# First batch's normalised tiles transposed on TensorE, weight conversion spread out, down halves in turn, residual adds on VectorE

## Chip, cores and metric

The kernel runs on one Trainium2 chip, as the same program on all 8 cores, each on its own 2 of the 16 batch rows. The metric is the device time in microseconds of the slowest core. The kernel before takes 1938.73 us, the median of 3 runs (1937.98 to 1943.05).

## What is computed

Cut to what matters, per batch row of 2048 tokens of width 1024, with 8 heads and a hidden size of 3072:

```python
xn = layernorm(x)
q = (xn @ Mq).reshape(B, H, C, 64); k = (xn @ Mk).reshape(B, H, C, 64)
v = (xn @ Mv).reshape(B, H, C, 128)
scores = einsum('bhqk,bhck->bhqc', q, k).reshape(B * H, C, C)
att = softmax(scores / 8, axis=1)            # over the query axis
out = einsum('bqhc,bhcd->bqhd', att.reshape(B, C, H, C), v)
x = x + layernorm(out.reshape(B, C, 1024))
h = silu(layernorm(x) @ Wg.T / 127) * (layernorm(x) @ Wu.T / 127)   # Wg, Wu, Wd: int32
x = x + layernorm(h @ Wd.T / 127)
```

## The kernel before

The queries, keys and values of a row are reshaped, not transposed, into heads, so a head's 2048 positions come from 256 tokens; the softmax runs over the query axis, so its sums can be multiplied into the values.

A core's 4096 tokens are 32 tiles of 128 tokens, 4 tiles to a block, 8 blocks. The program has three stages. Every engine executes its own list of instructions in order; `flush` (line 94) writes the five lists and puts the semaphore waits in front of the instructions.

**Ramp** (blocks 0 to 3, which are batch row 0). `ln1` (line 223) takes a tile's statistics on VectorE, a power on GpSimd (line 207, through `ln_stats`), applies them on VectorE (line 211), and turns the tile with a transposing DMA (`flip`, line 74, instruction line 75) into `xnT`. All transposing DMAs, loads and stores go through SyncE's queue (lines 72 and 75). `proj_units` (line 249) gives 16 units for a block, 8 matmuls of 512 columns each: 4 for q, 4 for k, 8 for v. Their results are copied out by VectorE and ScalarE in turn (`evac`, lines 243 and 244), then stored to `qk_d` and `v_d`. `proj_block` (line 550) starts a tile's `ln1` at every fourth unit, for the block that comes next. The q, k and v weights, and from tile 8 on two of the 24 gate and up weight tiles with every second tile (`convert`, line 546), are cast to bf16 by DMAs issued on GpSimd's queue.

**Stage 2** (blocks 4 to 7). The same units for batch row 1, with side work beside each: `s_unit` (line 336, one pair of score matmuls into the PSUM tile `Sp`, then an exponential on ScalarE) and `av_unit` (line 368, 8 matmuls of 128 columns into `Op`). A key tile K has two of each; 16 K make a group G, which is two token tiles. `v_scale` (line 360) divides the values by the softmax sums on VectorE. When a group ends, `ln2` (line 389) copies `Op` out, takes statistics, normalises (line 211), adds the input (line 427, on GpSimd), takes statistics again, normalises and turns the two tiles with transposing DMAs into `x2T`.

**Feed-forward** (8 blocks of 64 units): 48 gate and up units of 8 matmuls (`gate_unit`, `up_unit`) in the PSUM banks F0 and F1, then for each of 4 token tiles j four `down_unit`s of 12 matmuls that fill F0 and F1 in turns, matmul by matmul, then `ln4` (line 494): copies, statistics, normalisation on VectorE, addition on GpSimd, store. Side work for the next batch rows runs beside each unit; `LEAD` (line 27) is by how many K it is ahead of the block, and `beside` (line 593) and `run_side` (line 528) place it: two items a unit, except that the last down unit of a token tile has four and the first none.

Steps that must wait for others are put off by a planner's clock: `later` (line 77) puts a function on a list, `tick` (line 81) advances the clock by the planned cost of the TensorE work just written and runs what is due. So `ln2`'s parts come 2.0, 5.0, 10.5 and 13.5 us of that clock after the group's last matmul.

## Time and profile before

| | us |
|---|---|
| median of 3 runs | 1938.73 |
| the profiled execution, its own time | 1947.15 |
| its span on the slowest core (core 7) | 1945.6 |
| spans of the 8 cores | 1917.5 to 1945.6 |
| TensorE busy | 1708.7 (88%) |
| VectorE / ScalarE / GpSimd busy | 904.5 / 735.3 / 247.4 |

The profile is one execution on the slowest core. Busy times are sums over an engine's instructions; those of matmuls overlap, since they are pipelined, so what TensorE's work is worth is read from the distances in the chain of waits. The granted TensorE clock is a share of 2.4 GHz; its mean over the span is 0.961 on this core.

### The profile page before, as it was taken

Reading aid. Unit: us, or ns where it says so; the run is one execution under the profiler, and the core shown is the slowest. Engines: PE = TensorE matmul, PEld = TensorE weight load, DVE = VectorE, ACT = ScalarE, POOL = GpSimd, SP = SyncE. Lnnn points to the kernel's source line nnn. Section 1 sums busy time; section 2 is a strip of 40 time slices with the busy share of each in tenths; the row PEclk is TensorE's granted clock in tenths of the full one; section 3 lists DMA queues with packets and bytes.
Section 4 is the critical chain, followed back from the end, with each engine's and each line's share of the span. In section 5 each row is a group of like instructions: output and inputs, shape, how many; then the busy total and the mean of one; then the engine's idle time right before and its main releaser. Section 6 shows DMA issues by size and latency. Waiting matters only on the chain.

```text
span 1945.6 us, 31216 instructions; the slowest of 8 cores (1917.5 to 1945.6 us)
## 1 busy us (share of the span) xinstructions
PE 1708.7 (88%) x10752; PEld 797.9 (41%) x10752; DVE 904.5 (46%) x1905; ACT 735.3 (38%) x1329; POOL 247.4 (13%) x223
## 2 busy tenths in 40 slices
PE   0956389796999999999999999999999999999997
PEld 0422144342444444444444444444444444444343
DVE  2523135542454545454545454555455545545432
ACT  0100155352543354345434543454345434541110
POOL 1000000112011201120112011200211021103002
PEclk9977699897999999999999999999999999999999
DMA  9889969959843355335434543354345434551421
GB/s 194 178 166 164 175 162 226 194 165 201 247 159 117 117 184 158 120 122 192 146 116 130 185 154 112 126 187 155 109 128 192 148 108 141 168 152 49 148 97 44
DMA packets 178634, 293.55 MB, mean 151 GB/s; under 512 B 77744, under 2 KB 96176, under 8 KB 178096
## 3 DMA queue, kind: packets, MB, share of 16 engines
q1 hardware_dynamic: 171520, 268.48, 45.4%
q0 software_dynamic: 6960, 23.07, 8.8%
q8 instruction: 90, 1.47, 0.3%
q14 instruction: 64, 0.52, 0.1%
HBM read 260.05 MB, written 50.33 MB: 160 GB/s over the span
## 4 chain that ended last, share of the span: by engine, by line
PE 71%; DVE 10%; SPq 6%; DMA 4%; issue 4%; ACT 2%; POOL 2%; DVEq 0%; POOLq 0%; ACTq 0%
PE F L68 49%; PE Op L68 15%; PE Sp L68 7%; SPq L75 3%; SPq L72 3%; DVE bnB L202 2%; DVE bnB L203 2%; DMA xnT<-xn 2%; ACT E L355 2%; DMA x2T<-x 1%; DVE vt L365 1%; POOL x L427 1%; DVE ssum L362 1%; DVE y L211 1%; DVE th L452 1%
## 5 line engine op out<-in xcount | busy, mean ns | idle before, releaser
L68 PE MATMUL F<-x2T,wgu 128*128 128x512 bf16 x3072 | 735.0, 385 | 45.3 <-DMA wgu<-gu_bf 19.0
L355 ACT ACTIVATE E<-Sp 128x1024 bf16<-128x1024 f32 x512 | 523.4, 1022 | 527.9 <-PE Sp L68 527.7
L68 PEld LDWEIGHTS F<-x2T,wgu 128*128 128x128 bf16 x3072 | 287.7, 99 | 350.2 <-issue 78.9
L68 PE MATMUL F<-wd_sb,hT 128*128 128x512 bf16 x1536 | 346.7, 379 | 4.9 <-ACT y L498 2.6
L68 PE MATMUL Op<-vt,E 128*128 128x128 bf16 x4096 | 318.6, 221 | 17.7 <-DVE vt L365 17.7
L452 DVE SCALAR_TENSOR_TENSOR th<-th,F 128x512 f32<-128x512 f32 x192 | 131.8, 686 | 428.2 <-ACT th L448 427.9
L68 PEld LDWEIGHTS Op<-vt,E 128*128 128x128 bf16 x4096 | 232.1, 98 | 134.2 <-issue 132.1
L448 ACT ACTIVATE th<-F 128x512 f32<-128x512 f32 x192 | 114.6, 597 | 331.9 <-PE F L68 326.0
L68 PE MATMUL Sp<-qk 64*128 64x512 bf16 x1024 | 201.0, 389 | 33.6 <-ACT E L355 29.9
L68 PEld LDWEIGHTS F<-wd_sb,hT 128*128 128x128 bf16 x1536 | 146.1, 98 | 168.4 <-issue 9.1
L365 DVE TENSOR_SCALAR vt<-vt,rsx 128x1024 bf16<-128x1024 bf16 x256 | 179.9, 703 | 45.9 <-DVE rsx L364 45.9
L427 POOL TENSOR_TENSOR x<-x,y 128x1024 f32<-128x1024 f32 x64 | 154.6, 2424 | 62.1 <-DVE ssum L362 26.6
L68 PEld LDWEIGHTS Sp<-qk 64*128 64x128 bf16 x1024 | 50.2, 93 | 240.6 <-issue 239.9
L473 DVE TENSOR_TENSOR hT<-th,F 128x512 bf16<-128x512 f32 x192 | 131.8, 686 | 35.5 <-PE F L68 31.8
L207 POOL TENSOR_TENSOR rsB<-vfB,mhalf 128x1 f32<-128x1 f32 x64 | 40.6, 635 | 670.5 <-DVE vfB L205 670.5
L68 PE MATMUL Op<-xnT,wq 128*128 128x512 bf16 x128 | 36.1, 452 | 87.5 <-DMA xnT<-xn 87.5
L355 ACT ACTIVATION_READ_ACCUMULATOR E<-Sp 128x1 f32 x512 | 101.2, 198 | 0.0
L207 POOL TENSOR_TENSOR rsC<-vfC,mhalf 128x1 f32<-128x1 f32 x32 | 17.5, 547 | 630.4 <-DVE vfC L205 630.4
L362 DVE TENSOR_TENSOR ssum<-accx 128x1 f32<-128x1 f32 x256 | 51.8, 202 | 75.2 <-ACT E L355 75.2
L68 PE MATMUL F<-xnT,wq 128*128 128x512 bf16 x128 | 35.5, 427 | 35.0 <-DMA xnT<-xn 23.3
L500 DVE COPY y<-F 128x512 f32<-128x512 f32 x32 | 22.1, 690 | 94.8 <-PE F L68 94.8
L68 PE MATMUL F<-wv,xnT 128*128 128x512 bf16 x256 | 60.5, 379 | 2.8 <-DVE vst L243 1.5
(55 smaller groups left out, 758.1 us busy)
## 6 DMA issues: line engine op xcount, KB each, us to landing
wgu<-gu_bf SPq DMA_DIRECT2D x192, 512.0 KB, 3.6
vt<-v_d SPq DMA_DIRECT2D x256, 256.0 KB, 3.5
xl<-x SPq DMA_DIRECT2D x32, 512.0 KB, 5.9
x<-x SPq DMA_DIRECT2D x32, 512.0 KB, 5.4
out<-x SPq DMA_DIRECT2D x32, 512.0 KB, 2.9
gu_bf<-gu POOLq DMA_DIRECT2D x12, 1024.0 KB, 14.9
qk<-qk_d SPq DMA_DIRECT2D x16, 768.0 KB, 6.2
v_d<-vst SPq DMA_DIRECT2D x16, 512.0 KB, 7.7
```

The costliest lines, as they stand in the source:

```text
L68: "tensor", lambda t: t.matmul(out, lhsT, rhs, start=start, stop=stop),
L72: return self.put(eng, lambda e: e.dma_start(dst, src), waits, sem, 16)
L75: return self.put("sync", lambda e: e.dma_start_transpose(dst, src), waits, sem, 16)
L202: P.dve(lambda v: v.bn_stats(bn[:, 12 * s:12 * s + 6], src[:, 0:512]), *waits)
L207: return P.pool(lambda g: g.tensor_tensor(rs[:, s:s + 1], vf[:, s:s + 1], mhalf[:, 0:1], AL.pow), t, const_done)
L355: lambda s: s.activation(e[:, 1024 * c:1024 * (c + 1)], Sp[:, :], AF.Exp, scale=0.125, accum_out=accx[:, a:a + 1]), done, av_tok.get(K - 4))
L362: t = P.dve(lambda v: v.tensor_tensor(ssum[:, s:s + 1], accx[:, 2 * s:2 * s + 1], accx[:, 2 * s + 1:2 * s + 2], AL.add), exp_tok[K, 1])
L365: vs_tok[K] = P.dve(lambda v: v.tensor_scalar(v_[:, :], v_[:, :], rsx[:, s:s + 1], None, AL.mult), t, v_tok[K])
L427: return P.pool(lambda g: g.tensor_tensor(xt[:, :], xt[:, :], y[:, :], AL.add), *waits)
L448: tanh = P.act(lambda s: s.activation(t_[:, :], F[0][:, :], AF.Tanh, scale=1.0 / 254.0), done, th_read.get(i - 2), *(ramp_idle if i < 2 el ...
L452: bank_free["F0"] = gated[i] = P.dve(lambda v: v.scalar_tensor_tensor(t_[:, :], t_[:, :], 1.0, F[0][:, :], AL.add, AL.mult), tanh)
L473: lambda v: v.tensor_tensor(dst, t_[:, :], F[1][:, :], AL.mult), done, gated[i],
```

## The change

- **Tiles 0 to 19** (the first batch row and the first block of the second) are turned by 8 TensorE transposes each into a PSUM tile `tp` (which lies where `Sp` comes later) and one ScalarE copy into `xnT`; tiles 20 to 31 keep the transposing DMA. The identity matrix is built at the start from two iotas on GpSimd.
- **Order of the ramp**: the q units of blocks 0 and 1, then their k units, then their v units, then blocks 2 and 3; `qst` and `kst` are doubled. The q, k and v weight DMAs wait for the first tile of x.
- **Conversion**: 5 of the 12 DMAs in the ramp, each after a named unit has run on TensorE, one in each block of stage 2, three after stage 2.
- **Stage 2** starts its side work 5 units late (`QUIET`) and gets 38 K done instead of 36 (`LEAD` 6.0). The first four feed-forward weight tiles are loaded during block 7.
- **Down**: all 24 matmuls of F0, then all 24 of F1; each half is copied and gets its statistics by itself. Two side items at every unit.
- **`ln2` and `ln4`**: `Op` is copied out by halves; the normalisation is a ScalarE activation with scale and shift (a GpSimd instruction makes the shift); the residual addition is on VectorE.

```diff
-LEAD = 4.0
+LEAD = 6.0
+QUIET = 5
...
+    def ln_shift(mv, rs, nb, s, ready):
+        return P.pool(lambda g: g.tensor_scalar(
+            nb[:, s:s + 1], mv[:, 2 * s:2 * s + 1], rs[:, s:s + 1], -1.0, AL.mult, AL.mult), ready)
+
+    def ln_scale(y, rs, nb, s, *waits):
+        return P.act(lambda a: a.activation(y[:, :], y[:, :], AF.Identity, bias=nb[:, s:s + 1],
+                                            scale=rs[:, s:s + 1]), *waits)
+
+    def add_tile(xt, y, *waits):
+        return P.dve(lambda v: v.tensor_tensor(xt[:, :], xt[:, :], y[:, :], AL.add), *waits)
...
-            xn_read[T] = P.flip(dst, xn[T % 3][:, :], q_xnT[4 * (blk % 2) + j],
-                                t, proj_done.get(blk - 2))
+            if blk >= 5:
+                xn_read[T] = xnT_tok[T] = P.flip(dst, xn[T % 3][:, :], q_xnT[4 * (blk % 2) + j], t, over)
+            else:
+                P.later(1.0, lambda: turn(t))
...
+        def turn(t):
+            bank = tp[T % 2]
+            for dt in range(8):
+                first = [t, tp_free.get(T - 2), ident_done] if dt == 0 else ()
+                done = P.put("tensor", lambda e, dt=dt: e.transpose(
+                    bank[:, 128 * dt:128 * (dt + 1)], xn[T % 3][:, 128 * dt:128 * (dt + 1)],
+                    ident[:, :]), first, "c_tensor" if dt == 7 else None)
+            xn_read[T] = done
+            xnT_tok[T] = tp_free[T] = P.act(lambda a: a.copy(dst, bank[:, :]), done, over)
...
+    def unload(G, c, done):
+        lo, hi = 512 * c, 512 * (c + 1)
+        busy = ln2_done.get(G - 1, [None, None])
+        t0 = P.act(lambda a: a.copy(y2[0][:, lo:hi], Op[0][:, lo:hi]), done, busy[0])
+        t1 = P.dve(lambda v: v.tensor_copy(y2[1][:, lo:hi], Op[1][:, lo:hi]), done, busy[1])
+        op_free[G, c] = [t0, t1]
...
+        def scale(d):
+            t = ln_scale(y2[d], rsB, nbB, a + d, shift[d])
+            P.later(1.2, lambda: residual(d, t))
+
+        def residual(d, t):
+            n = 2 * G + d
+            x1_done[d] = add_tile(x1[n % 8], y2[d], t, x1_tok[n])
+            if d:
+                ln2_done[G] = [x1_done[0], x1_done[1]]
+                P.later(0.5, stats3)
...
-        P.later(2.0, stats)
-        P.later(5.0, residual)
-        P.later(10.5, stats3)
-        P.later(13.5, flip)
-
-    def add_tile(xt, y, *waits):
-        return P.pool(lambda g: g.tensor_tensor(xt[:, :], xt[:, :], y[:, :], AL.add), *waits)
+        P.later(1.5, stats)
+        P.later(5.0, lambda: scale(0))
+        P.later(7.0, lambda: scale(1))
...
+        half = part // 2
+        for ht in range(12 * (part % 2), 12 * (part % 2) + 12):
+            first = []
+            if ht == 0:
+                first = [bank_free[f"F{half}"], h_done[NHT * n + NHT - 2], *wd_tok]
+            elif ht == NHT - 1:
+                first = [h_done[NHT * n + NHT - 1]]
...
+    early_ln = {0: 4, 1: 5, 2: 6, 24: 8, 25: 9, 26: 10, 27: 11,
+                32: 12, 34: 13, 36: 14, 38: 15, 48: 16, 50: 17, 52: 18, 54: 19}
+    early_conv = {22: 0, 28: 1, 36: 2, 44: 3, 52: 4}
+    for u, unit in enumerate(first + rest):
+        if u in early_ln:
+            ln1(early_ln[u])
+        if u == 2:
+            ln1(7)
+        unit()
+        if u in early_conv:
+            convert(early_conv[u], ("c_tensor", P.count["c_tensor"]))
+        P.tick(8 * MM)
...
     for blk in range(4, 8):
-        proj_block(blk, narrow, beside_proj)
+        for u, unit in enumerate(proj_units(blk, narrow)):
+            if u % 3 == 0 and u < 12 and blk < 7:
+                ln1(4 * (blk + 1) + u // 3)
+            unit()
+            if u == 8:
+                convert(blk + 1, ("c_tensor", P.count["c_tensor"]))
+            if blk == 7 and u == 4:
+                xl_idle = [xl_free[T] for T in range(28, 32)]
+                for i in range(4):
+                    load_wgu(i)
+            P.tick(8 * MM)
+            at = 16 * (blk - 4) + u + 1 - QUIET
+            if at > 0:
+                run_side(int(4 * (32 + LEAD) * at / (64 - QUIET)))
```

How the instructions move, at three places. **TensorE, from the program's start** (`Op` holds the projections here, `tp` the turned tiles). Before:

```order
L110 UNCONDITIONAL_BRANCH
L68 MATMUL Op<-xnT,wq 128x512 x32
L68 MATMUL Op<-xnT,wk 128x512 x32
L68 MATMUL Op<-wv,xnT 128x512 x64
L68 MATMUL Op<-xnT,wq 128x512 x32
```

With the change:

```order
L269 MATMUL tp<-ident,xn 128x128 x32
L69 MATMUL Op<-xnT,wq 128x512 x16
L269 MATMUL tp<-ident,xn 128x128 x8
L69 MATMUL Op<-xnT,wq 128x512 x8
L269 MATMUL tp<-ident,xn 128x128 x8
L69 MATMUL Op<-xnT,wq 128x512 x8
L269 MATMUL tp<-ident,xn 128x128 x16
L69 MATMUL Op<-xnT,wq 128x512 x32
L69 MATMUL Op<-xnT,wk 128x512 x64
L69 MATMUL Op<-wv,xnT 128x512 x80
```

The first four tiles are turned ahead of the first unit, the next four between the first four units, and wk and wv are first used after 8 and 16 units instead of 4 and 8.

**VectorE, where a group's `ln2` runs among gate and up units** (`th` and `hT` are the gate and up products, `x` the residual tiles, `y` the attention output). Before:

```order
L473 TENSOR_TENSOR hT<-th,F 128x512
L211 TENSOR_SCALAR y_0<-y_0,mvB,rsB 128x1024
L211 TENSOR_SCALAR y_1<-y_1,mvB,rsB 128x1024
L452 SCALAR_TENSOR_TENSOR th<-th,F 128x512
L362 TENSOR_TENSOR ssum<-accx 128x1
L364 RECIPROCAL rsx<-ssum 128x1
L365 TENSOR_SCALAR vt<-vt,rsx 128x1024
L473 TENSOR_TENSOR hT<-th,F 128x512
L202 BN_STATS bnB<-x_4 128x6
```

With the change:

```order
L521 TENSOR_TENSOR hT<-th,F 128x512
L500 SCALAR_TENSOR_TENSOR th<-th,F 128x512
L402 TENSOR_TENSOR ssum<-accx 128x1
L404 RECIPROCAL rsx<-ssum 128x1
L405 TENSOR_SCALAR vt<-vt,rsx 128x1024
L240 TENSOR_TENSOR x_4<-x_4,y_0 128x1024
L521 TENSOR_TENSOR hT<-th,F 128x512
L240 TENSOR_TENSOR x_5<-x_5,y_1 128x1024
L217 BN_STATS bnB<-x_4 128x6
```

The two normalisations are gone from VectorE, and the two additions stand in it, one after the other's up product, right ahead of the second statistics.

**TensorE, at the end of a feed-forward block** (`Sp` and `Op` are the side work). Before:

```order
L68 MATMUL F<-wd_sb,hT 128x512 x12
L68 MATMUL Sp<-qk 128x512 x2
L68 MATMUL Op<-vt,E 128x128 x8
L68 MATMUL Sp<-qk 128x512 x2
L68 MATMUL Op<-vt,E 128x128 x8
L68 MATMUL F<-x2T,wgu 128x512 x16
L68 MATMUL Sp<-qk 128x512 x2
```

With the change:

```order
L69 MATMUL F<-wd_sb,hT 128x512 x12
L69 MATMUL Sp<-qk 128x512 x2
L69 MATMUL Op<-vt,E 128x128 x8
L69 MATMUL F<-x2T,wgu 128x512 x8
L69 MATMUL Sp<-qk 128x512 x2
L69 MATMUL Op<-vt,E 128x128 x8
```

No two score pairs follow each other any more without a unit between them; before, they did so after each of the four token tiles.

## Rows read from the trace of the kernel before

**Rows 1.** The page's first line.

```profile
span 1945.6 us, 31216 instructions; the slowest of 8 cores (1917.5 to 1945.6 us)
```

**Rows 2.** TensorE's waits, 0 to 236 us: us in total, times, longest us.

```profile
PE Op L68 <- DMA xnT<-xn: 87.5, 3, 46.2
```

**Rows 3.** SyncE's queue in order of time, ramp: start us, us.

```profile
22.88 13.69 SPq L75 DMA_TRANSPOSE xnT<-xn  x1
...
210.22 16.07 SPq L72 DMA_DIRECT2D v_d<-vst  x2
```

**Rows 4.** DMA issues, 0 to 250 us: KB each, median us to landing.

```profile
xl<-x SPq DMA_DIRECT2D x25, 512.0 KB, 5.8
...
wv<-mv POOLq DMA_DIRECT2D x1, 2048.0 KB, 39.5
...
wq<-mq POOLq DMA_DIRECT2D x1, 1024.0 KB, 17.4
```

**Rows 5.** VectorE in order of time, the first two tiles' normalisations.

```profile
8.03 0.81 DVE L211 TENSOR_SCALAR xn<-xl,mvA,rsA 128x1024 bf16<-128x1024 f32 x1 [0.82 <-POOL rsA L207]
...
11.40 0.81 DVE L211 TENSOR_SCALAR xn<-xl,mvA,rsA 128x1024 bf16<-128x1024 f32 x1 [0.80 <-POOL rsA L207]
```

**Rows 6.** Busy time in 0 to 240 us: then granted clock, DMA share, GB/s.

```profile
0.00:240.00 240.00, 123.24 (x524) 53.00 (x524) 71.22 (x139) 22.11 (x37) 18.13 (x35) 0.85 0.93 174
```

**Rows 7.** Chain that ended last, undisturbed stretches: start us, us, what.

```profile
299.97 1.73 PE F L68 x8
...
302.02 0.55 PE Op L68 x8
...
594.60 2.59 PE F L68 x12
```

**Rows 8.** TensorE's waits, 236 to 460 us.

```profile
PE F L68 <- DMA wgu<-gu_bf: 19.0, 1, 19.0
PE F L68 <- DVE rsx L364: 11.7, 1, 11.7
```

**Rows 9.** All engines in order of time, around 334 us.

```profile
322.57 10.38 SPq L75 DMA_TRANSPOSE xnT<-xn  x1
...
334.31 0.89 SPq L72 DMA_DIRECT2D x<-x  x2
...
341.29 4.63 POOL L427 TENSOR_TENSOR x<-x,y 128x1024 f32<-128x1024 f32 x2 [9.61 <-DMA x<-x]
```

**Rows 10.** Chain that ended last: first gate units of two blocks.

```profile
1039.46 6.14 PE F L68 x16
...
1232.73 5.09 PE F L68 x16
```

**Rows 11.** TensorE's waits in that block, 1040 to 1233 us.

```profile
PE Sp L68 <- ACT E L355: 3.2, 4, 0.8
PE Op L68 <- DVE vt L365: 2.5, 2, 1.4
PE F L68 <- DMA x2T<-x: 2.2, 2, 1.2
PE F L68 <- DVE ssum L362: 1.5, 1, 1.5
```

**Rows 12.** VectorE and GpSimd in order of time, the same block.

```profile
1118.29 5.03 POOL L427 TENSOR_TENSOR x<-x,y 128x1024 f32<-128x1024 f32 x2 [0.88 <-DVE y L211]
...
1121.47 2.12 DVE L365 TENSOR_SCALAR vt<-vt,rsx 128x1024 bf16<-128x1024 bf16 x1 [0.17 <-DVE rsx L364]
```

**Rows 13.** Groups of instructions: busy us, mean ns of one.

```profile
L68 PE MATMUL Op<-vt,E 128*128 128x128 bf16 x4096 | 318.6, 221 | 17.7 <-DVE vt L365 17.7
...
L393 DVE COPY y<-Op 128x1024 f32<-128x1024 f32 x16 | 19.6, 1224 | 13.7 <-PE Op L68 13.7
L392 ACT COPY y<-Op 128x1024 f32<-128x1024 f32 x16 | 16.1, 1006 | 0.5 <-PE Op L68 0.5
```

**Rows 14.** Chain that ended last: the last matmuls.

```profile
1924.72 10.60 PE F L68 x48
```

More of the change, by code:

```diff
@@ L177, in build @@
     xl = [sb(f"xl{i}", [128, 1024], F32, ramp) for i in range(4)]
+    xn = [sb(f"xn{i}", [128, 1024], BF16, ramp) for i in range(3)]
     wq = sb("wq", [128, 8 * 512], BF16, ramp)
@@ L268, in qk_unit @@
         def qk_unit(which, i):
-            w, st = (wq, qst) if which == 0 else (wk, kst)
-            ready = [w_tok[which], *(xn_read[4 * blk + j] for j in range(4))]
+            w, st = (wq, qst[par]) if which == 0 else (wk, kst[par])
+            ready = [w_tok[which], *(xnT_tok[4 * blk + j] for j in range(4))]
             name, ap, done = group(lambda dt: w[:, 512 * dt + 128 * i:512 * dt + 128 * (i + 1)],
@@ L376, in av_unit @@
                 if h % 4 == 0 and d == 0:
-                    waits = [vs_tok[K]] + (op_free.get(G - 1, []) if t == 0 else [])
-                end = h == 7 and d == 1
+                    waits = [vs_tok[K]] + (op_free.get((G - 1, part), []) if t == 0 else [])
+                end = h % 4 == 3 and d == 1
                 tok = P.mm(Op[d][:, 128 * h:128 * (h + 1)], e[:, col + 128 * d:col + 128 * (d + 1)],
@@ L495, in ln4, with half_out @@
+        if part % 2:
+            half_out(n, j, half, tok)
+    def half_out(n, j, half, done):
         m = 4 * n + j
         y, s = y4[m % 2], m % 2
-        busy = ln4_done.get(m - 2)
-        c0 = bank_free["F0"] = P.act(lambda a: a.copy(y[:, 0:512], F[0][:, :]), down_tok[0], busy,
-                                     *(ramp_idle if m < 2 else ()))
-        c1 = bank_free["F1"] = P.dve(lambda v: v.tensor_copy(y[:, 512:1024], F[1][:, :]), down_tok[1],
-                                     busy, *(ramp_idle if m < 2 else ()))
@@ L502, in ln4 @@
-        ready = []
-        def stats():
-            ready.append(ln_stats(y, bnC, mvC, vfC, rsC, s, EPS4, c0, c1))
-        def residual():
-            t = ln_apply(y, y, mvC, rsC, s, ready[0])
+        busy, lo = ln4_done.get(m - 2), 512 * half
+        if half == 0:
+            t = P.act(lambda a: a.copy(y[:, 0:512], F[0][:, :]), done, busy)
+        else:
+            t = P.dve(lambda v: v.tensor_copy(y[:, 512:1024], F[1][:, :]), done, busy)
+        bank_free[f"F{half}"] = t
+        def stats():
+            o = 12 * s + 6 * half
+            b = P.dve(lambda v: v.bn_stats(bnC[:, o:o + 6], y[:, lo:lo + 512]), t)
+            if half:
+                b = P.dve(lambda v: v.bn_aggr(mvC[:, 2 * s:2 * s + 2], bnC[:, 12 * s:12 * s + 12]), b)
+                b = P.dve(lambda v: v.tensor_scalar(
+                    vfC[:, s:s + 1], mvC[:, 2 * s + 1:2 * s + 2], EPS4, None, AL.add), b)
+                b = P.pool(lambda g: g.tensor_tensor(
+                    rsC[:, s:s + 1], vfC[:, s:s + 1], mhalf[:, 0:1], AL.pow), b, const_done)
+                b = ln_shift(mvC, rsC, nbC, s, b)
+                P.later(2.5, lambda: scale(b))
@@ L509, in residual, with scale @@
+        def scale(ready):
+            t = ln_scale(y, rsC, nbC, s, ready)
+            P.later(1.2, lambda: residual(t))
+        def residual(t):
             ln4_done[m] = add_tile(x1[m % 8], y, t)
-            P.later(4.0, store)
+            P.later(1.0, store)
         def store():
@@ L591, in build, with beside @@
         u = 0
-        def beside(cost, extra=0):
+        def beside(cost):
             P.tick(cost)
-            f = n + (u + extra) / UNITS
+            f = n + u / UNITS
             run_side(int(4 * (32 * (1 + f) + LEAD)))
```

127 lines of the change are left out of this document (56 added, 71 removed).

## The prediction, made before the changed kernel ran

> **What bounds the kernel now.** I read the page first: the span of the slowest core is 1945.6 us [rows 1]. Second, I took from the chain of waits what TensorE's work costs where nothing disturbs it, since busy times of pipelined matmuls say little. The chain's pieces give 1.73 us for a unit of 8 wide matmuls, 0.55 for 8 value matmuls and 2.59 for a down unit of 12; between the first two of them lies a pair of score matmuls, from 299.97 + 1.73 to 302.02, or 0.32 [rows 7]. So the whole of TensorE's work is 128 projection units x 1.73 = 221.4, plus 256 K x 2 x (0.32 + 0.55) = 445.4, plus 8 blocks x (48 x 1.73 + 16 x 2.59) = 995.8, together 1662.7 us. The span is 283 us longer, and the question is where those 283 lie.
>
> Third, TensorE's waits in the ramp: three waits for transposing DMAs of `xnT` ahead of projections into `Op` hold 87.5 us, the longest 46.2 [rows 2]. SyncE's queue, in order of time, shows why: one transposing DMA holds the queue for 13.69 us and a value store for 16.07 [rows 3], and the loads of x behind them go out that much later. The first 240 us have a DMA share of 0.93 and a mean granted clock of 0.85 of 2.4 GHz [rows 6]. The ramp's 64 units would need 110.7 us and get about 236, so some 125 us are lost here.
>
> Fourth, stage 2 [rows 8, 9]: 19.0 us of waiting for the first gate weights, whose loads are issued only when stage 2 is over, and 11.7 us behind VectorE. That one begins at SyncE: a transposing DMA holds the queue 10.38 us, so the residual tiles are asked for at 334.31 only; GpSimd adds them from 341.29 to 345.92; the power for the next `ln1` stands behind those adds, VectorE waits for it, and with it all copies out of PSUM.
>
> Fifth, a feed-forward block. From first gate unit to first gate unit it is 1232.73 - 1039.46 = 193.3 us [rows 10]; its own work with 32 K is 124.5 + 55.7 = 180.2. So 13 us a block are lost, 91 over seven. TensorE's waits name 9.4 of them [rows 11]; and the first two gate and up units take 6.14 us where two units are worth 3.46, so 2.7 go to a slow start [rows 10]. The last 10.3 us, from the end of the last matmul at 1935.3 [rows 14], are the tail. What is left of the 283, about 57, is stage 2 and the last block.
>
> **The ramp.** The transposing DMAs of tiles 0 to 19 leave it. The weight DMAs now start after the first x, 5.8 us [rows 4], instead of at 1.5; wq then took 17.4, so the first unit starts at 23 instead of 46. wv took 39.5, so it is there at about 45, and its first use is 16 units later, at about 58: hidden. The first four tiles are ready by then: VectorE's first two normalisations start 11.40 - 8.03 = 3.4 us apart [rows 5], so four are done by 19, and a turn and a copy follow. First units after a long idle time are slow, by 2.7 us in [rows 10]; I keep 3 us for that.
>
> The added transposes: 16 tiles x 8 after the first unit. No row has a transpose. The nearest is the value matmul, with the same 128 x 128 operands: 0.55 us for 8 in the chain [rows 7], 0.221 us for one in its group's mean, which counts overlap twice [rows 13]. I take the first, as these too come eight in a row: 16 x 0.55 = 9 us; the other end is 28. The rule that speaks against this is in the Trainium skill (TensorE: Matmul & The Clock Gate, Part 4: PE-mode transpose): a 128 x 128 bf16 transpose was measured at about 390 ns alone and 275 within a kernel. By it the sum below would be some 26 to 41 us higher; no run so far shows one.
>
> The copies into `xnT` are ScalarE's, 1.0 us each by its copy of the same size [rows 13]; it has a copy every second unit, 3.5 us, so they are covered. Not covered are tiles 4 to 7 and 8 to 11: one is started at each unit, 2.3 us with its transposes, while VectorE needs 3.4 and has copies in between. The transposes have fixed places in TensorE's list, so it waits for them: 4 x 1.1 twice, say 8 us, and 3 for loads. Ramp: 110.7 + 23 + 3 + 9 + 11 = 157 us, 46 of them lost. The ends of the waits are 0 and 30.
>
> **Stage 2.** Its 19.0 go: the weights are loaded during block 7, and the x buffers they overwrite are free by then. The 11.7 should shrink: GpSimd has no adds any more, so the powers are not held up. But VectorE now waits itself for the residual tile, whose load is asked for 4.7 us of the planner's clock ahead of the add and took 7 us in the crowded stretch [rows 9]: 2 us each, twice. New is the start: values can be read back only after the last ramp stores, and such a store held the queue 16.07 us [rows 3]; the five units without side work cover 8.7. I take 8 lost there, 4 for the residual loads and 4 for the slower start after it: 16, with ends of 3 and 36. Three conversions now follow stage 2 and share the DMA engines with the down weights; gate weights are loaded three units' pairs ahead, 15.6 us, and are not at risk at 6 us a load.
>
> **The blocks.** (a) Two score pairs never follow each other now, so the 3.2 us for the exponential go. (b) The group that ends a block ends 2 K, some 14 us, earlier, so the 2.2 for `x2T` and the slow start's 2.7 go. (c) The value scaling waited 2.5 us in all [rows 11]: it ran 2.12 us while GpSimd's two adds took 5.03 [rows 12]. With the adds on VectorE this falls to about 0.5. Each add is worth 1.22 there, as the copy of as many columns [rows 13]; the ends are 0.6, if it runs at twice that, and 2.5, GpSimd's own. 64 x 1.22 = 78 us are added to VectorE and 64 normalisations of 0.81 [rows 5], 52 us, leave it; beside that it no longer shares its time with GpSimd's adds. (d) The 1.5 us stay: the second statistics still come as one piece ahead of the gate product, now with an add ahead of them. ScalarE takes the 64 normalisations at 1.0 us [rows 13]; beside gate and up it has room for one per unit pair. I add 1 us a block for this. Of 13 us, 3.2 + 4.9 + 2.0 go and 1 comes: 4 remain, 28 in seven blocks; the ends are 0 and 13 each. The last block loses 2 more. F0's copy now runs under F1's matmuls. The tail keeps its 10: half the statistics are done early, but one hand-off more is in it.
>
> **Sum.** 1662.7 + 46 + 16 + 30 + 10 = 1765 us of span. The profiled execution took 1.5 more than its span, and lies 8.4 above the median of the three runs; the cores differ (1917.5 to 1945.6) mostly by their ramps, and the ramp is shorter now, so I take 6 off: **1760 us**. Its own range is 1735 to 1795.
>
> **Rivals.** *Ramp bound by bytes.* If the DMA engines, not the turning, bind the ramp, then 240 us at 174 GB/s are 41.8 MB [rows 6], of which 20 turned tiles (0.26 MB each) and one conversion go: 35.6 MB or 205 us, 48 more than my 157, so 1808. For it: the share of 0.93. Against: the waits name the transposing DMAs alone [rows 2], and most of the bytes are stores and conversions that nobody waits for at once. The Trainium skill (Advanced Engine Details and Errata, X-Bar Transpose) says transposing DMAs are as fast as others; by that rule this rival is right, since then only their bytes go. That one of them holds the queue for 13.69 us speaks against it [rows 3].
>
> *Slow transposes:* at 0.221 us each, 19 more: 1779.
>
> *The blocks keep their loss.* If VectorE's adds and ScalarE's normalisations cost what GpSimd's cost, 13 a block remain: 7 x 9 = 63 more, 1823. For it: VectorE holds everything up in order, and the adds wait for ScalarE. Against: the score pairs and `x2T` are half of the 13, and these do not depend on it.
>
> *Slower than before.* Each of 64 normalised tiles now goes VectorE, GpSimd twice, ScalarE, VectorE, and each of these queues stands while it waits. If that costs TensorE p us a tile, the gain is used up at p = (1939 - 1760) / 64 = 2.8; at 3.5 it is 1984. The nearest price is the present hand-over to GpSimd: at most the 1.4 and 1.5 us waits around one group of two tiles [rows 11], half of that p.
>
> **Chances.** Forecast 0.58, slow transposes 0.10, bytes 0.12, blocks 0.14, slower 0.04, anything between 1830 and 1933 0.02. A measurement of this kernel tells 0.3% from no change; every case but the fourth rival is far beyond that: faster 0.95, same 0.01, slower 0.04. The range goes from 1735 to 1830, so that it holds the first three rivals.
>
> **What would show it.** Right: the first projection unit at about 23 us; no wait over 10 us in the ramp; the first gate unit at about 157 + 110.7 + 38 x 1.74 + 16 = 350 us; blocks of 184 us; no double score pairs and no wait for `x2T`; the value scaling never at 2 us. Wrong: score pairs starting long after 175 us would be the bytes or the stores; blocks of 190 or more with waits for `y` on ScalarE or `x` on VectorE would be the hand-offs; eight transposes in 1.8 us or more, the slow transposes.

## The result, and the profile after the change

The changed kernel takes **1839.4 us** (median of 4 executions, 1833.61 to 1848.19) against 1938.84 for the kernel before on the same chip: a ratio of 0.949, with a 95% interval from 0.945 to 0.953. It is faster, as forecast, but 79 us above the forecast of 1760 and 9 above the upper end of the range. The profiled execution took 1833.61 us. Ratios here and below leave out executions in which the cores of a die ran at a lower granted clock and the kernel took longer.

The page's first line after, which answers to [rows 1].

```profile
span 1831.5 us, 31659 instructions; the slowest of 8 cores (1810.5 to 1831.5 us)
```

114 us of span are gone. The ramp first: TensorE's waits from 0 to 162 us (in all, times, longest), to be held beside [rows 2].

```profile
PE tp L269 <- DVE xn L226: 29.4, 11, 10.8
PE Op L69 <- ACT xnT L273: 2.5, 2, 1.2
```

The waits for transposing DMAs, 87.5 us, are gone. What stands in their place are waits of the new transposes for VectorE's normalisation; the longest, 10.8, is the start of the program. TensorE's list in order of time (start, duration, what, idle time ahead) shows the first unit and the price that no row of before had:

```profile
21.07 1.01 PE L269 MATMUL tp<-ident,xn 128*128 128x128 bf16 x8 [2.44 <-DVE xn L226]
23.33 5.43 PE L69 MATMUL Op<-xnT,wq 128*128 128x512 bf16 x16 [1.25 <-ACT xnT L273]
...
90.32 0.61 PE L269 MATMUL tp<-ident,xn 128*128 128x128 bf16 x8 [1.05 <-DVE xn L226]
...
160.40 7.07 PE L69 MATMUL F<-xnT,wq 128*128 128x512 bf16 x32
...
175.33 0.61 PE L69 MATMUL Sp<-qk 64*128 64x512 bf16 x2 [4.40 <-DMA qk<-qk_d]
```

The first projection unit starts at 23.3 us, the eight transposes of a tile fill 0.61 us of TensorE's records (1.01 in the first four tiles; the granted clock is 1.00 in both places), and at 160.4 stage 2 begins. Matmul records overlap: the unit behind the tile at 90.32 starts at 90.77, so a tile takes 0.45 us of TensorE's time. Now stage 2, TensorE's waits from 162 to 410 us, against [rows 8]:

```profile
PE F L69 <- DMA x2T<-x: 35.8, 1, 35.8
PE Sp L69 <- ACT E L395: 21.4, 20, 1.6
PE Sp L69 <- DMA qk<-qk_d: 4.4, 1, 4.4
PE Op L69 <- DVE vt L405: 1.4, 1, 1.4
```

The waits for gate weights (19.0) and for `rsx` (11.7) are gone, but one wait of 35.8 us for `x2T` is new. The engines' lists in order of time, just ahead of it, show where it comes from:

```profile
346.43 0.55 POOL L73 DMA_DIRECT2D gu_bf<-gu  x1 [47.64 <-PE Op L69]
346.82 0.97 SPq L73 DMA_DIRECT2D x<-x  x2
361.04 1.23 DVE L240 TENSOR_TENSOR x<-x,y 128x1024 f32<-128x1024 f32 x1 [7.43 <-DMA x<-x]
370.32 1.78 POOL L73 DMA_DIRECT2D gu_bf<-gu  x3 [1.10 <-PE Op L69]
370.37 32.67 SPq L76 DMA_TRANSPOSE x2T<-x  x2
406.99 3.57 PE L69 MATMUL F<-x2T,wgu 128*128 128x512 bf16 x8 [35.79 <-DMA x2T<-x]
```

The last three conversions are released by the end of the projections at 370.32; 0.05 us later SyncE issues the two transposing DMAs that the first gate unit waits for, and they hold its queue for 32.67 us. The hold of the queue is one sign of it, and not the measure. Core 0 of the same execution shows

```profile
369.44 3.86 SPq L76 DMA_TRANSPOSE x2T<-x  x2
```

and TensorE waits 26.6 us there all the same. On five of the eight cores the queue is free after 3 to 5 us; on all eight the second of the two DMAs lands 0.9 to 1.7 us after the last conversion. So what is late is the landing, the arrival of the data. A smaller meeting of the same kind stands above it: conversion 8 goes out at 346.43, the residual loads at 346.82, and VectorE's add gets its tile 14 us later. The `x2T` wait is on all eight cores, 25.2 to 35.8 us.

The blocks: the first gate units of two neighbouring blocks in TensorE's list, to be held beside [rows 10],

```profile
969.94 1.89 PE L69 MATMUL F<-x2T,wgu 128*128 128x512 bf16 x8
...
1153.98 1.89 PE L69 MATMUL F<-x2T,wgu 128*128 128x512 bf16 x8
```

and TensorE's waits between them, to be held beside [rows 11]:

```profile
PE Sp L69 <- ACT E L395: 2.1, 2, 1.1
PE F L69 <- DVE hT L521: 0.8, 1, 0.8
PE F L69 <- DVE ssum L402: 0.4, 1, 0.4
```

A block takes 184.0 us instead of 193.3, and its named waits are 3.3 us instead of 9.4; the slow start is gone too, the first unit is an ordinary 1.89. (Before, five such blocks take 192.1 to 193.3. The slow start was one of the granted clock, which is a share of 2.4 GHz: 0.50, so 1.2 GHz, from 1037.8 to 1044.6 us, behind waits of 0.81 and 1.04 us; after the change it is 1.00 from 970 to 1154.) The groups of the same block (busy time, mean ns) answer to [rows 12, 13]:

```profile
L405 DVE TENSOR_SCALAR vt<-vt,rsx 128x1024 bf16<-128x1024 bf16 x32 | 15.6, 486 | 5.6 <-DVE rsx L404 5.6
L240 DVE TENSOR_TENSOR x<-x,y 128x1024 f32<-128x1024 f32 x8 | 9.8, 1220 | 1.6 <-ACT y L236 1.6
L236 ACT ACTIVATE y<-y,nbC,rsC 128x1024 f32<-128x1024 f32 x4 | 5.0, 1240 | 6.8 <-POOL nbC L232 6.8
```

The value scaling takes 0.49 us, an add takes 1.22 on VectorE, a normalisation 1.24 on ScalarE. The one block that doesn't fit is the first, 406.99 to 601.87: 194.9 us. Two residual loads among the casts of the down weights take 16.5 and 17.3 us, TensorE's waits behind its first unit are 8.0 us instead of 3.3, and the granted clock is 0.50 at 407.0 to 412.7, 481.0 to 484.4 and 491.3 to 494.6, each time behind such a wait or from within it. TensorE is busy for 12 us of these; half of that, 6 us, is my estimate of what the clock costs.

### The profile page after: what moved, and what is told of

Same layout as the page of the kernel before. It is cut to its first block, busy times and chain, and to the rows that moved or that the text cites. A ratio compares the mean times of both kernels' runs of the same rounds, so it can differ in the third digit from the quotient of the medians.

```text
span 1831.5 us, 31659 instructions; the slowest of 8 cores (1810.5 to 1831.5 us)
## 1 busy us (share of the span) xinstructions
PE 1700.1 (93%) x10912; PEld 803.5 (44%) x10912; DVE 860.6 (47%) x1922; ACT 830.6 (45%) x1429; POOL 130.8 (7%) x225
## 4 chain that ended last, share of the span: by engine, by line
PE 79%; DMA 7%; DVE 6%; issue 3%; ACT 2%; POOL 2%; SPq 0%; DVEq 0%; ACTq 0%; POOLq 0%
PE F L69 55%; PE Op L69 16%; PE Sp L69 8%; DMA xl<-x 3%; DMA x2T<-x 2%; DMA x<-x 2%; ACT E L395 1%; DVE bnB L217 1%; DVE bnB L218 1%; DVE x L240 1%; POOL nbC L232 1%; DVE th L500 1%; POOL rsC L557 1%; DMA qk<-qk_d 1%; DVE bnA L217 0%
## 5 line engine op out<-in xcount | busy, mean ns | idle before, releaser
L69 PE MATMUL F<-x2T,wgu 128*128 128x512 bf16 x3072 | 725.5, 381 | 49.7 <-DMA x2T<-x 35.8
L405 DVE TENSOR_SCALAR vt<-vt,rsx 128x1024 bf16<-128x1024 bf16 x256 | 124.7, 487 | 46.8 <-DVE rsx L404 46.8
L240 DVE TENSOR_TENSOR x<-x,y 128x1024 f32<-128x1024 f32 x64 | 77.9, 1219 | 25.8 <-DMA x<-x 13.7
L552 DVE BATCH_NORM_STATS2 bnC<-y 128x6 f32<-128x512 f32 x64 | 44.4, 693 | 78.0 <-ACT y L545 74.7
L236 ACT ACTIVATE y<-y,nbC,rsC 128x1024 f32<-128x1024 f32 x32 | 39.7, 1240 | 87.1 <-POOL nbC L232 87.1
L557 POOL TENSOR_TENSOR rsC<-vfC,mhalf 128x1 f32<-128x1 f32 x32 | 24.2, 756 | 743.2 <-DVE ssum L402 447.1
L547 DVE COPY y<-F 128x512 f32<-128x512 f32 x32 | 22.1, 692 | 83.6 <-PE F L69 79.1
L69 PE MATMUL Op<-wv,xnT 128*128 128x512 bf16 x256 | 56.4, 379 | 0.0
```

What stands on the lines that cost most here:

```text
L69: "tensor", lambda t: t.matmul(out, lhsT, rhs, start=start, stop=stop),
L236: return P.act(lambda a: a.activation(y[:, :], y[:, :], AF.Identity, bias=nb[:, s:s + 1], scale=rs[:, s:s + 1]), *waits)
L240: return P.dve(lambda v: v.tensor_tensor(xt[:, :], xt[:, :], y[:, :], AL.add), *waits)
L405: vs_tok[K] = P.dve(lambda v: v.tensor_scalar(v_[:, :], v_[:, :], rsx[:, s:s + 1], None, AL.mult), t, v_tok[K])
L547: t = P.dve(lambda v: v.tensor_copy(y[:, 512:1024], F[1][:, :]), done, busy)
L552: b = P.dve(lambda v: v.bn_stats(bnC[:, o:o + 6], y[:, lo:lo + 512]), t)
```

## Experiments

Two questions: what holds the transfers in stage 2, and which part of the change shortened the blocks. Times are of one execution unless a ratio is given; a ratio is to the kernel before on the same chip, and that of the change is 0.949. Blocks and waits are those of the slowest core.

**1. Three conversions out of the way.**

```diff
     for c in range(9, 12):
-        convert(c, proj_done[7])
+        convert(c, proj_done[7], x2T_tok[2], x2T_tok[3])
```

> The last three weight conversions wait for the two x2T transposes at the end of stage 2, instead of being issued in the same microsecond. Theory (a conversion holds the DMA engines for what is issued beside it): the two transposes hold SyncE's queue some 3 us instead of 32.67, TensorE's wait for x2T falls from 35.8 to 3 to 6, and the kernel gets 25 to 33 us faster, about 1810 instead of 1839. Rival (the transposes are slow by themselves, behind a value store that was issued 6 us earlier): the wait stays above 20 us and the time within 10 us of the change's. Second rival (the group ends too late anyway): the wait stays above 15 us with transposes that take 3.

Ratio 0.943 (0.939 to 0.948), 1826.36 to 1828.83 us. SyncE's queue and TensorE's list in order of time:

```profile
372.99 3.33 SPq L76 DMA_TRANSPOSE x2T<-x  x2
378.26 3.03 PE L69 MATMUL F<-x2T,wgu 128*128 128x512 bf16 x8 [4.45 <-DMA x2T<-x]
```

TensorE's waits of this kernel from 410 to 600 us:

```profile
PE F L69 <- DMA wgu<-gu_bf: 19.4, 4, 12.7
```

The hold is 3.33 us without conversions beside it, and the wait is 4.4 (2.5 to 5.0 over the eight cores). That the conversions cause the wait for `x2T` is shown. The first gate unit starts 28.7 us earlier, at 378.26. But the first block takes 218.8 us instead of 194.9: the conversions now run beside the loads of gate weights, for which TensorE waits up to 12.7 us. The wait was moved more than removed: the span is 4.9 us shorter and the time some 11, with ratios whose intervals overlap, where I expected 25 to 33.

**2. One conversion beside, two after.** This asks whether the hold grows with the bytes beside it.

```diff
-        convert(c, proj_done[7])
+        convert(c, proj_done[7], *((x2T_tok[2], x2T_tok[3]) if c > 9 else ()))
```

> One of the three conversions stays beside the two x2T transposes, the other two wait for them. Theory: what the transposes lose is the time that the conversions beside them take, so one of three gives a third: the transposes hold the queue 9 to 14 us, TensorE waits 9 to 16 us for x2T, and the time lies about 10 us above the run with all three behind. Rival (any conversion in flight blocks a transpose altogether, or none does): a hold as long as with three, or as short as with none.

1829.59 us; SyncE's queue:

```profile
370.85 12.81 SPq L76 DMA_TRANSPOSE x2T<-x  x2
```

With 0, 1 and 3 conversions beside them, the same two DMAs hold the queue of the slowest core 3.3, 12.8 and 32.7 us, and TensorE waits for them 2.5 to 5.0, 10.1 to 16.0 and 25.2 to 35.8 us over the eight cores: some 10 us for each conversion of 1 MB. The time is that of run 1, where I expected some 10 us more: what the later first gate unit (386.17) costs comes back in the first block, 211.6 us here.

**3. All tiles turned by DMA again**, and **4. the same with no conversions in the ramp.** These ask what turning on TensorE was worth, and what had made the transposing DMAs slow in the first place.

```diff
-            if blk >= 5:
+            if blk >= 0:
...
-    s_first += [tp_free[18], tp_free[19]]
```

and for the second also

```diff
-    early_conv = {22: 0, 28: 1, 36: 2, 44: 3, 52: 4}
+    early_conv = {}
...
-            if u == 8:
-                convert(blk + 1, ("c_tensor", P.count["c_tensor"]))
+            g = 16 * (blk - 4) + u
+            if g % 6 == 5 and g // 6 < 9:
+                convert(g // 6, ("c_tensor", P.count["c_tensor"]))
```

> All 32 tiles are turned by DMA again; the order of the units, the spread conversions and all else stay as in the change. If the TensorE transposes are what shortened the ramp: TensorE's waits for xnT in the ramp come back with 50 us or more, the first score pair comes after 215 us instead of 175, and the kernel is 35 to 60 us slower than the change. If the order of the units and the later conversions did it: first score pair before 190 us, and less than 15 us slower.

> As the run with all tiles turned by DMA, but no conversion is issued in the ramp; the first nine are spread over stage 2, one every six units. Theory (conversions and the weight casts are what hold transposing DMAs): after the weights have landed the transposes in the ramp hold SyncE's queue 1 to 3 us each, no wait for xnT after 60 us is above 5 us, and the first score pair comes before 195 us. Rival (transposing DMAs are slow beside any load and store): holds of 5 us and more stay, and the first score pair comes after 205 us.

1862.51 and 1853.62 us. Conversions and transposing DMAs of the first in order of time:

```profile
61.52 1.23 SPq L76 DMA_TRANSPOSE xnT<-xn  x1
...
115.46 0.56 POOL L73 DMA_DIRECT2D gu_bf<-gu  x1
...
117.12 14.89 SPq L76 DMA_TRANSPOSE xnT<-xn  x1
```

and of the second:

```profile
185.26 0.56 POOL L73 DMA_DIRECT2D gu_bf<-gu  x1 [2.48 <-PE Sp L69]
185.59 10.54 SPq L76 DMA_TRANSPOSE xnT<-xn  x1
```

A transposing DMA alone holds the queue 1.23 us. Eleven in these two traces were issued within 8 us after a conversion; ten held it 6.2 to 18.4 us, one 1.5. The first score pair starts at 217.97 us in run 3, at 184.64 in run 4 and at 175.33 with the change: 33 of the 43 us that turning on TensorE won in the ramp are won as well by taking the conversions out of it. But run 4 gives most of that back in stage 2, where the nine conversions now run: TensorE waits 23.2 us for one `xnT`, and the first gate unit comes at 431.36, only 8 us ahead of run 3's. Run 3 is 43 us behind the change at the first score pair, 32.6 at the first gate unit (439.63), and 23 to 29 at the end (against 1839.4, and 1833.61 for the profiled execution), less than the 35 to 60 I expected. Of the 10 us between the first two, 6.6 are a shorter wait for `x2T` (29.1), which lies within what the eight cores of the change show.

**5 to 7. The parts of the blocks' gain, each undone alone:** adds on GpSimd, 4 units of lead, F0 and F1 matmul by matmul.

```diff
-        return P.dve(lambda v: v.tensor_tensor(xt[:, :], xt[:, :], y[:, :], AL.add), *waits)
+        return P.pool(lambda g: g.tensor_tensor(xt[:, :], xt[:, :], y[:, :], AL.add), *waits)
```

```diff
-            run_side(int(4 * (32 * (1 + f) + LEAD)))
+            run_side(int(4 * (32 * (1 + f) + 4.0)))
```

```diff
-        half = part // 2
-        for ht in range(12 * (part % 2), 12 * (part % 2) + 12):
...
+        for ht in range(6 * part, 6 * part + 6):
+            for half in range(2):
...
-                beside(12 * MM)
+                beside(12 * MM, 1 if part == 3 else 0)
```

> The two residual adds go back to GpSimd, all else as in the change. Theory (GpSimd's adds slow VectorE beside them and stand ahead of the powers): the value scaling is back above 0.6 us in its mean (0.487 with the change, 0.703 before), TensorE's waits for vt come back (about 2 us a block), and a block from first gate unit to first gate unit takes 187 to 190 us instead of 184.0. Rival (the adds were never worth anything, the order alone shortened the blocks): blocks of 184 to 185 us and no waits for vt.

> Side work beside the feed-forward units runs 4 units of lead as before instead of 6, so the group that ends a block ends about 2 K later; all else as in the change. Theory (the lead is what took away the wait for x2T and the slow start): the wait for x2T at the block's first gate unit is back at about 2 us, with a slow start of about 2.7, so blocks of 187 to 189 us. Rival (half of the statistics early and the scaling on ScalarE shorten the chain enough, or the lead only moves work): blocks of 184 to 185 and no wait for x2T.

> Down units are again F0 and F1 matmul by matmul, and after each token tile two side items follow each other; all else as in the change. Theory (halves in turn took the waits of double score pairs): the waits of score pairs for the exponential go from 2.1 to about 3 to 5 us a block and TensorE waits about 1 more for copies of F, so blocks of 186 to 188 us. Rival (side items never needed the spacing once the lead is longer): 184 to 185 us.

1834.21, 1842.08 and 1866.88 us; blocks of 183.7, 184.6 and 187.6 us. TensorE's waits over six blocks (600 to 1690 us) in the change,

```profile
PE Sp L69 <- ACT E L395: 11.4, 11, 1.1
```

with 4 units of lead, where `x2T` comes back with 4.4 us in all,

```profile
PE F L69 <- DMA x2T<-x: 4.4, 5, 1.7
```

and with F0 and F1 mixed:

```profile
PE Sp L69 <- ACT E L395: 27.9, 27, 1.9
```

Only the order of the down units is worth much alone: 3.6 us a block, 29 over eight, and the score pairs' waits go from 11.4 to 27.9, which is 2.7 of the 3.6. (Run 7 undoes two things at once, the halves in turn and the spacing of the side items.) With the adds back on GpSimd the block is even 0.3 shorter, although single instructions of that run show what they do to VectorE (from 1200 to 1385 us: shortest, median and longest, ns):

```profile
L226 DVE TENSOR_SCALAR x<-x,mvB,rsB x4: 797/806/2840, 1231.9 to 1320.8; 128x1024 bf16<-128x1024 f32 x4
```

The long one, at 1320.8, runs beside an add on GpSimd; in the change all these take 0.80. Single value scalings take up to 2.1 us again too, though their mean is 0.54 from 600 to 1690 us and not above 0.6 as I expected. It costs nothing: TensorE waits for none of them.

**8 and 9. Do they cover for each other?** Normalisations back on VectorE alone; then these, the adds on GpSimd and 4 units of lead together (the edits of 5 and 6 added).

```diff
-            t = ln_scale(y2[d], rsB, nbB, a + d, shift[d])
+            t = ln_apply(y2[d], y2[d], mvB, rsB, a + d, ready[d])
...
-            t = ln_scale(y, rsC, nbC, s, ready)
+            t = ln_apply(y, y, mvC, rsC, s, ready)
```

> The 64 normalisations go back to VectorE (subtract and multiply in place, no shift on GpSimd), adds stay on VectorE; all else as in the change. So far the blocks' gain of 9.2 us has 3.6 from the halves in turn, 0.6 from the lead and nothing from the adds, each undone alone. Theory A (the scaling on ScalarE brings the rest): blocks of 187 to 190 us. Theory B (lead, adds and scaling cover for each other, so that undoing one alone costs nothing): blocks of 184 to 185 us.

> Normalisations on VectorE, adds on GpSimd and 4 units of lead, all three as before at once; halves in turn stay. Theory B (they cover for each other): blocks of 188 to 190 us (193.2 less the 3.6 of the halves), with waits for vt, x2T and ssum back at some 5 us together. Theory A: as in the run with the normalisations on VectorE alone, plus 0.6 for the lead. If neither, 184 to 186, the rest lies in the halves of the copies out of Op, which stay as changed here.

1838.2 and 1878.03 us; blocks of 183.9 to 185.2 (184.6 in the mean) and of 191.5 us. TensorE's waits over the same six blocks with all three undone:

```profile
PE F L69 <- DMA x2T<-x: 27.0, 5, 5.4
PE F L69 <- DVE ssum L402: 10.8, 6, 1.8
```

One by one the three (lead, adds, normalisations) cost 0.6, -0.3 and 0.6 us; together 7.5, of which 5.4 are the wait for `x2T` ahead of the first gate unit. So they do cover for each other. I read it so: each shortens the chain from a group's last product to its `x2T`, or gives it time, and any of them undone alone leaves it short enough; which two of the three would be enough no run shows. (My figure was 188 to 190, and the wait for vt did not come back.)

**10. Casts spread over the first block.**

```diff
-    for c in range(9, 12):
-        convert(c, proj_done[7])
...
+    late = {1: [("g", 9)], 3: [("g", 10)], 5: [("g", 11)]}
+    for c in range(12):
+        late.setdefault(7 + (5 * c) // 4, []).append(("d", c))
...
+                if n == 0 and unit is gate_unit:
+                    for kind, c in late.get(ht, ()):
+                        if kind == "g":
+                            convert(c, ("c_tensor", P.count["c_tensor"]))
+                        else:
+                            load_wd(c, ("c_tensor", P.count["c_tensor"]), *ramp_idle)
```

> The last three conversions run beside gate units 1, 3 and 5 of the first block, and the twelve down-weight casts one by one beside later gate units, each held until TensorE is there; all else as in the change. Theory (casting DMAs hold every transfer issued beside them, so they belong where nothing is issued): the two x2T transposing DMAs hold SyncE's queue under 5 us instead of 32.7, the x2T wait ahead of the first gate unit is under 5 us instead of 35.8, no wait for gate weights is over 3 us, the first block takes 184 to 190 us instead of 194.9, and the time is about 1805 us (34 below the change). Rival (what is saved ahead of the first gate unit comes back as waits for gate or down weights or residual tiles inside the first block): 1825 to 1835 us, as when the conversions were only put behind the transposes.

Ratio 0.937 (0.932 to 0.943), profiled execution 1815.7. The three executions that the ratio is of took 1815.7 to 1825.53 us, where I expected 1805. A miss in part: the wait for `x2T` falls to 3.1 us, but the first block takes 200.9, with a wait of 7.5 for gate weights. Gate-weight loads beside the conversions at 390.56, 400.98 and 411.38 are late, as the chain shows:

```profile
403.26 26.32 DMA wgu<-gu_bf
```

**11. All conversions ahead of the feed-forward, in quiet stretches**, the residual tiles asked for six K earlier, the down casts spread from gate unit 3 on.

```diff
-    early_conv = {22: 0, 28: 1, 36: 2, 44: 3, 52: 4}
+    early_conv = {18: 0, 24: 1, 30: 2, 38: 3, 46: 4, 54: 5}
...
+    late_conv = {(4, 8): 6, (5, 3): 7, (5, 13): 8, (6, 6): 9, (6, 13): 10, (7, 2): 11}
...
+            if t == 9:
+                load_x1(2 * G)
+                load_x1(2 * G + 1)
```

> All twelve conversions before the feed-forward (six in the ramp, six in stage 2 away from the residual loads and transposing DMAs), the residual tiles asked for six K earlier, the twelve down-weight casts one by one beside gate units 3 to 19 of the first block. Theory (the loss is where a cast meets a transfer that TensorE needs soon): x2T wait under 5 us, no residual wait over 2 us, no gate-weight wait over 2 us, first gate unit at about 360 to 370 us, first block 184 to 188, time about 1785 us. Rival (the DMA engines are full until all casts are through, so that the wait only moves): first score pair or the first blocks later by as much, 1815 to 1830 us.

Ratio 0.926 (0.919 to 0.932), profiled execution 1799.9. TensorE's waits from 182 to 410 us:

```profile
PE Sp L69 <- ACT E L395: 22.1, 20, 2.0
PE Sp L69 <- DMA qk<-qk_d: 6.7, 1, 6.7
PE F L69 <- DMA x2T<-x: 2.1, 1, 2.1
```

The first gate unit starts at 384.0 instead of 406.99, and the first block takes 184.2 instead of 194.9: 23 + 11 of the 33.5 us between the two spans. The same bytes are cast, so it is not their number that costs these 34 us, but where they meet something urgent. It stays some 15 us above what I expected: the first gate unit should have come at 360 to 370, and the waits for the exponential are all still there.

**12. The same with projection units of stage 2 in two halves**, side items behind each.

```diff
                 done = P.mm(ap, lhs(dt), rhs(dt), dt == 0, dt == 7, first, done=dt == 7)
+                if dt == 3 and between:
+                    between[0]()
```

> As the run before with all conversions early, and in stage 2 each projection unit is cut into two halves of four matmuls with side items behind each, so that two score pairs seldom follow each other. Theory (the 21 us of waits for the exponential in stage 2 come from two score pairs with only one half of a value product between them): those waits fall under 8 us and the time by 12 to 16 us against the run before. Rival (ScalarE or the loads bind stage 2): less than 5 us.

Ratio 0.924 (0.919 to 0.929), profiled execution 1795.99: no difference to run 11 that is clear of the intervals, where I expected 12 to 16 us. Yet the waits for the exponential fall from 22.1 to 3.0 us, and six of the eight cores take 1770 to 1784 us. Core 4, at 1769.9, reaches its first gate unit at 355.93. Cores 5 and 7, at 1794.2 and 1792.1, set the time. Core 7, TensorE's, GpSimd's and SyncE's lists:

```profile
282.25 0.58 POOL L73 DMA_DIRECT2D gu_bf<-gu  x1 [1.21 <-PE Sp L69]
285.08 18.16 SPq L73 DMA_DIRECT2D qk_d<-kst  x3
302.42 0.55 POOL L73 DMA_DIRECT2D gu_bf<-gu  x1 [10.54 <-PE Sp L69]
304.00 17.89 SPq L76 DMA_TRANSPOSE xnT<-xn  x1
321.68 1.01 PE L69 MATMUL Op<-vt,E 128*128 128x128 bf16 x8 [14.13 <-DVE vt L407]
```

A transposing DMA met a conversion once more; on core 4 it went out 4 us earlier and held 1.66. The three stores ahead of it were held 18.16 us, behind the conversion at 282.25.

**13. That conversion behind that DMA.**

```diff
-                convert(late_conv[blk, u], ("c_tensor", P.count["c_tensor"]))
+                convert(late_conv[blk, u], ("c_tensor", P.count["c_tensor"]), xnT_tok[31] if blk == 6 and u > 12 else None)
```

> As the split run, but the conversion that was issued at 302.4 us beside the last xnT transposing DMA waits until that DMA has landed. In the split run six cores took 1770 to 1784 us and cores 5 and 7 1794 and 1792; on core 7 that transposing DMA held the queue 17.89 us, the vt loads behind it came late (waits of 14.1 for vt, 5.2 for xnT), on core 4 it held 1.66. Theory (that one meeting is what makes the two cores slow, and what hides the gain of the split units): the transposing DMA holds under 5 us on every core, no vt wait over 4 us, the slowest core at about 1782, the time 1780 to 1786. Rival (the kst stores ahead of it, 14 to 18 us, are the cause, or another core is hit by chance): a core still at 1790 or more, time unchanged at 1792 to 1796.

Ratio 0.920 (0.914 to 0.926), median 1794.06 us on another chip; the interval overlaps that of run 12 (median 1794.48), so no gain is shown. The transposing DMA holds under 2 us on all eight cores and the long wait for vt is gone, as the theory has it; but core 7 shows the rival beside it:

```profile
291.13 18.29 SPq L73 DMA_DIRECT2D qk_d<-kst  x3
311.94 1.47 SPq L76 DMA_TRANSPOSE xnT<-xn  x1
322.25 20.32 SPq L73 DMA_DIRECT2D vt<-v_d  x2
```

Conversions went out at 288.30 and 319.16, and these stores and loads followed each by 3 us; TensorE waits 4.4 us for that `xnT`. So stores and loads of SyncE's queue are held as well; in the four executions the slowest core was 7, 2, 1 and 4. Which core is hit, and whether it can be avoided without shrinking the 23 MB that are cast, stays open. Runs 12 and 13 are the fastest here, about 8% below the kernel before and, by the ratios, some 3% below the change.

## Why the prediction was right and wrong

**Right: the work and the ramp.** The first unit came at 23.3 us (23 forecast) and the ramp ended at 160.4 (157). Eight transposes take 0.45 us from start to start where I had taken 0.55 from the value matmul, so the row that they resembled was about the right price. The waits behind the first unit are 13.8 us (11 forecast). The 3 us for a slow start came at another place than I put them: the clock is 1.00 at the first unit, and 0.50 from 37.3 to 44.0 us, behind a wait of 2.7. The Trainium skill (TensorE: Matmul & The Clock Gate, Part 4: PE-mode transpose) gives 275 to 390 ns for one; here eight in a row give 0.61 / 8 = 76 ns each, and no run has one alone, so for a row of them the trace differs, and the rival of slow transposes falls. The rival of the ramp bound by bytes falls too: its waits name no transfer.

**Right in sum, wrong in its parts: the blocks.** 184.0 us a block were forecast and measured, and that they agree so well is luck. Step (a), 3.2 for the score pairs, holds in size, 3.6 when undone, though the wait that it was taken from only fell from 3.2 to 2.1 us. Steps (b) and (c) do not hold as separate terms. I gave 4.9 to the longer lead and 2.0 to the adds on VectorE; alone these are worth 0.6 and -0.3. They and the scaling on ScalarE are one term of about 7.5 us, of which each covers most. With the 3.6 that makes 11.1, more than the 9.3 gained, so these two overlap as well. What took away the wait for vt, my reason for (c), stays open: it is gone with the adds on GpSimd too. The rival that the blocks keep their loss falls, and so does that of slower hand-offs.

**Wrong: stage 2.** The step that failed reads "16, with ends of 3 and 36". By the trace it is 406.99 - 160.4 - 110.7 - 38 x 1.74 = 69.8 us. The step took the three conversions behind stage 2 as harmless; they made the two transposing DMAs issued beside them land late. Three things are in the 69.8:

- 35.8 us for `x2T`, which no term held. I did look at the three conversions, but only at the gate weights beside them, and called these "not at risk". Issued in the same microsecond were the two transposing DMAs of the first block. The rows were at hand: [rows 3] has such a DMA at 13.69 us and [rows 9] one at 10.38, and I read this as their nature, whereas run 3 shows 1.23 without a cast beside them. Just ahead of the second a conversion goes out (its row stands below this list), and the first stands among the casts of the q, k and v weights. Had I asked what was in flight beside the slow ones, these rows would have priced three conversions at about 30 us. And the gate weights were at risk: 12.7 us in run 1.
- 21.4 us of score pairs waiting for the exponential. Stage 2 now puts 38 K behind 59 units, 2.6 side items a unit, so that two score pairs often share a gap; run 12, which spreads them, has 3.0. Before it was 9.7 us, which I had left out of the rows I summed, as I listed only the two longest waits there. My sentence that two score pairs never follow each other is true of the blocks alone.
- 4.4 for `qk`, 1.4 for vt, and 6.8 unnamed. These are within the 16. Of the 6.8, some 5 go by my estimate to a granted clock of 0.50 at 173.9 to 180.5, 184.1 to 187.4 and 276.3 to 279.6 us, in which TensorE is busy for 10 us.

The conversion ahead of the slow transposing DMA of [rows 9], in GpSimd's list of the kernel before:

```profile
318.91 0.55 POOL L72 DMA_DIRECT2D gu_bf<-gu  x1
```

Block 0 adds 10.9 us, some 5 in waits among the down casts and their residual loads and some 6 in the low clock behind them and behind the wait for `x2T`; with the casts moved, in run 11, it takes 184.2. The ramp adds 3.4. Together 53.8 + 10.9 + 3.4 = 68 us, against 1831.5 - 1765 = 66.5 that the span is longer than forecast. The other 13 us are the correction at the end: I went from a span of 1765 down to 1760 for the median, and the median lay 7.9 above the span.

**What the casts do.** The two transposing DMAs take 3.9 us from issue to landing alone (median of the two, slowest core), and 13.9 and 35.0 beside one and three conversions. They land when the casts do: in the change and in run 2 the second lands from 0.2 us before the last conversion issued with it to 1.7 after, on each of the eight cores. The Trainium skill (DMA: Bandwidth & Descriptors, Queues, rings and completion order) says that each DMA engine takes the queues that it has work for in turn, a packet at a time. I would have read from that rule that a short transfer gets through early beside a long one, and here it does not. But the packets agree with the rule and not with that reading of it (queue: number of packets, MB, share of the engines). q0 is GpSimd's queue and q1 SyncE's; in the change, from 373 to 402 us,

```profile
q0 software_dynamic: 114, 2.62, 74.0%
q1 hardware_dynamic: 170, 0.04, 4.7%
```

from 402 to 407 us, with the last conversion landing at 405.3,

```profile
q1 hardware_dynamic: 1630, 0.40, 81.0%
```

and in run 1, without conversions beside them, from 372.9 to 378.2 us:

```profile
q1 hardware_dynamic: 2112, 0.52, 85.0%
```

A packet of the conversions has 23 KB in the mean, one of the transposing DMAs a quarter of a KB. While the large ones run, not two of the small ones go with each of them, 170 in 29 us; when they are through, the other 1600 follow in 5. Turns packet by packet would give this picture. That they are the reason is argued and not shown: no run changed the size of a packet, or put an uncast DMA of as many bytes beside.

Core 4 of run 12 reaches its first gate unit at 355.93 and a span of 1769.9, against the 350 and 1765 of the forecast. That is the best core of one execution, in a kernel that also splits its units and asks for residual tiles earlier, so it does not confirm the forecast. It does say that the sum of the work can nearly be reached where casts and urgent transfers do not meet, and who meets whom on the DMA engines is what the sum lacked.

## What to carry to other kernels

When a profile shows one DMA slow, look at what was in flight beside it, and in what packets, before pricing it as slow by nature; and when a change moves large casting transfers, list for their whole duration every transfer that somebody waits for soon, not only the one they feed. Changes that shorten the same chain must be undone together as well as singly, since each hides what the others are worth. In a kernel on several cores the slowest sets the time, so a saving shows only when it holds on all of them.

## What the runs showed of the hardware that was not expected

- Casting DMAs issued from GpSimd make what is issued beside them from SyncE land late, by about their own time: TensorE waits for two transposing DMAs 2.5 to 5.0, 10.1 to 16.0 and 25.2 to 35.8 us over eight cores beside none, one and three conversions of 1 MB. SyncE's queue need not be held for it: on core 0 of the change it is free after 3.86 us, and the wait is 26.6.
- Two transposing DMAs of 128 x 1024 bf16 are some 2100 packets of a quarter of a KB; the packets of the conversions beside them have 23 KB in the mean, and from 373 to 402 us of the change only 170 of the small ones went beside 114 of the others.
- Eight 128 x 128 bf16 transposes in a row on TensorE take 0.61 us, and 1.01 in the program's first four tiles, at a granted clock of 1.00 both times; why is open.
- A VectorE normalisation of 128 x 1024 takes 0.80 us; beside an add on GpSimd some take 2.84, and in the blocks of run 5 this cost TensorE nothing.
